# Two graph layers on eight cores: attention tiles at fixed chunks of a block, x1 rows moved to ScalarE, another form of the mask bit test, another order in the tail

### What is the reference?

```python
def l0(user_feat, item_feat, adj, W_item, b_item, W_user, b_user):
    h = item_feat @ W_item.T + b_item
    b = user_feat @ W_user.T + b_user
    return relu(adj @ h + b)

def l1(h, adj, W, a):
    Wh = h @ W                                   # W 128 x 128
    e = leaky_relu(Wh @ a[:128] + (Wh @ a[128:]).T, 0.2)
    attention = softmax(where(adj > 0, e, -9e15), axis=1)
    return elu(attention @ Wh)

x = layernorm(x + l0(x, item_feat, adj, W_item, b_item, W_user, b_user))   # x 10000 x 128, adj 10000 x 10000
x = layernorm(x + l1(x, adj, W, a))
```

### What does the change do?

The 70 evenly spaced slots become chunks 1, 5, 9, 13 and 17 of each block from 4 on (1, 5, 9, 13 in the last), as far as the rows of a tile exist: blocks 4 to 11 get five tiles, the later ones four, together 72, and 7 tiles are left after the last chunk. The x1 rows (a normalization of the z rows, from PSUM) are made by ScalarE's ACTIVATE, one chunk later, with a shift -mean*rstd that VectorE computes; the rows of the last block stay on VectorE. The mask's bit test takes its bit as a per-partition scalar. In the tail one tile stands before the z rows instead of two, and the scores and rows of the last block stand one tile earlier on VectorE.

```diff
 def layer2_slots():
-    lo, hi, n = place(FIRST + 1, 0), place(NB - 1, 16), STEPS - 9
-    slots = {}
-    for b in range(n):
-        g = lo + (hi - lo) * b // (n - 1)
-        slots[g] = b
-    return slots, n
+    slots, b = {}, 0
+    for k in range(FIRST + 1, NB):
+        for c in (1, 5, 9, 13, 17) if k < NB - 1 else (1, 5, 9, 13):
+            if b < TPB * (k - 1):
+                slots[place(k, c)] = b
+                b += 1
+    return slots, b
...
     # TensorE, after the last chunk
             attend(L2_REST)
-            attend(L2_REST + 1)
             z_rows(NB - 1)
-            for b in range(L2_REST + 2, STEPS):
+            for b in range(L2_REST + 1, STEPS):
                 attend(b)
...
     # VectorE
             def scores(batch):
                 dve.wait_ge(deviations, batch + 1)
+                if batch > 0:
+                    dve.wait_ge(rows_made, blocks_of(batch - 1)[-1] + 1)
                 nc.vector.reciprocal(rstd[:, 0:n], std[:, 0:n]).then_inc(rstd_made, 1)
                 dve.wait_ge(rstd_made, batch + 1)
+                if batch < batch_of(NB - 1):
+                    nc.vector.scalar_tensor_tensor(out=row_shift[:, 0:n], in0=mv[:, 0:n, 0], scalar=-1.0, in1=rstd[:, 0:n],
+                                                   op0=ALU.mult, op1=ALU.mult).then_inc(row_shifts_made, 1)
...
-                nc.vector.tensor_tensor(unpacked[:, b % PROBS, :], packed[:, b // BITS, 0:MASK_WORDS],
-                                        bit_of[:, b % BITS:b % BITS + 1].to_broadcast([P, MASK_WORDS]), ALU.bitwise_and).then_inc(mask_unpacked, 1)
+                nc.vector.tensor_scalar(unpacked[:, b % PROBS, :], packed[:, b // BITS, 0:MASK_WORDS],
+                                        bit_of[:, b % BITS:b % BITS + 1], None, ALU.bitwise_and).then_inc(mask_unpacked, 1)
...
                 if k == FIRST:
-                    if 12 <= c < 12 + FIRST:
-                        rows(c - 12)
-                    if c == 15:
+                    if c == 16:
                         own_rows()
                 if k > FIRST:
                     if c == 11:
                         scores(batch_of(k - 1))
-                        rows(k - 1)
                 if g in SLOTS:
                     weigh(SLOTS[g])
-                if g == CHUNKS - 3:
-                    weigh(L2_REST)
+                if g >= CHUNKS - 2:
+                    weigh(L2_REST + g - (CHUNKS - 2))
             k = NB - 1
-            weigh(L2_REST + 1)
             residual(k)
             weigh(L2_REST + 2)
             row_stats(k)
+            scores(batch_of(k))
+            last_rows()
             weigh(L2_REST + 3)
-            scores(batch_of(k))
-            rows(k)
-            weigh(L2_REST + 4)
             ab_columns(batch_of(k))
-            for b in range(L2_REST + 5, STEPS):
+            for b in range(L2_REST + 4, STEPS):
                 weigh(b)
...
     # ScalarE
+            def rows(k):
+                act.wait_ge(row_shifts_made, batch_of(k) + 1)
+                act.wait_ge(scores_made, batch_of(k) + 1)
+                if k == 0:
+                    act.wait_ge(h_product, NCH)
+                if TPB * (k + 1) > RING:
+                    act.wait_ge(step_contracted, TPB * (k + 1) - RING)
+                for t in range(tiles_of(k)):
+                    bank, at = z_of(k, t)
+                    m = tile_slot(k) + t
+                    last = nc.scalar.activation(x1[:, (k * TPB + t) % RING, :], bank[:, at:at + D], ACT.Identity, bias=row_shift[:, m:m + 1],
+                                                scale=rstd[:, m:m + 1])
+                last.then_inc(rows_made, 1)
...
                 if k == FIRST:
+                    if 13 <= c < 13 + FIRST:
+                        rows(c - 13)
                 if k > FIRST:
+                    if c == 12:
+                        rows(k - 1)
```

More of the change, by code:

```diff
@@ L126, in layer2_slots @@
 def layer2_slots():
-    lo, hi, n = place(FIRST + 1, 0), place(NB - 1, 16), STEPS - 9
-    slots = {}
-    for b in range(n):
-        g = lo + (hi - lo) * b // (n - 1)
-        assert g >= place(min(b // TPB + 2, NB - 1) if b >= FIRST_TILES else FIRST + 1, 0) and g not in slots
-        slots[g] = b
-    return slots, n
+    slots, b = {}, 0
[5 more added lines that the diff above has]
+    return slots, b
 SLOTS, L2_REST = layer2_slots()
@@ L201, in two_graph_layers @@
         rstd = sb("rstd", [P, FIRST_TILES])
+        row_shift = sb("row_shift", [P, FIRST_TILES])
         ts = sb("ts", [P, FIRST_TILES, 2])
@@ L252, in two_graph_layers @@
         rstd_made = sem("rstd_made")
+        row_shifts_made = sem("row_shifts_made")
         scores_made = sem("scores_made")
@@ L676, in scores, with last_rows @@
                 last.then_inc(scores_made, 1)
[L678 to L684, removed]
+            def last_rows():
+                k = NB - 1
+                dve.wait_ge(step_contracted, TPB * (k + 1) - RING)
                 for t in range(tiles_of(k)):
```

### What does the profiler show before the change?

How to read it: one execution, slowest core, us unless ns; L and a number is a source line. 1 busy time by engine, 2 the same in 40 slices (tenths; PEclk the granted TensorE clock), 3 DMA queues, 4 the chain that set the end, 5 groups by cost and what they waited for, 6 DMA issues and landing times.

```text
span 1374.2 us, 16130 instructions; the slowest of 8 cores (1363.2 to 1374.2 us)
## 1 busy us (share of the span) xinstructions
PE 1310.1 (95%) x5566; PEld 1001.9 (73%) x5566; DVE 1215.8 (88%) x1522; ACT 992.4 (72%) x1138; POOL 162.6 (12%) x127
## 2 busy tenths in 40 slices
PE   5999999989999999999999999999999999999985
PEld 5766765757777777767777777777777777777872
DVE  4999999899888989879989888988999888999876
ACT  5999998677767767667767676767777767677653
POOL 1111111030210201010102010102020210102010
PEclk9999999999999999999999999999999999999998
DMA  8999999989999999999999999999999999999830
GB/s 256 315 305 325 314 316 279 336 291 325 324 327 306 334 320 329 314 298 308 334 322 313 330 305 328 328 325 301 336 320 335 310 334 295 336 320 331 255 133 20
DMA packets 65746, 416.81 MB, mean 303 GB/s; under 512 B 7454, under 2 KB 9600, under 8 KB 19456
## 3 DMA queue, kind: packets, MB, share of 16 engines
q1 hardware_dynamic: 65664, 415.78, 93.5%
HBM read 415.11 MB, written 0.64 MB: 303 GB/s over the span
## 4 chain that ended last, share of the span: by engine, by line
PE 66%; ACT 12%; DMA 8%; DVE 8%; issue 5%; SPq 1%; DVEq 0%; ACTq 0%
PE bank L471 17%; PE bank L466 17%; PE bank L467 17%; PE bank L518 12%; DMA area_r<-in_adj 8%; ACT adj_hi L892 7%; ACT mask_out L899 4%; DVE adj_lo L588 4%; DVE prob L736 2%; PE bank L502 1%; PE bank L490 1%; DVE area_x L688 1%; ACT h_hi L881 1%; DVE unpacked L720 0%; SPq L359 0%
## 5 line engine op out<-in xcount | busy, mean ns | idle before, releaser
L892 ACT CAST adj_hi<-area_r 128x1024 fp32r<-128x1024 f32 (+2 forms) x800 | 792.4, 1018 | 341.6 <-PE bank L471 208.1
L588 DVE TENSOR_TENSOR adj_lo<-area_r,adj_hi 128x1024 fp32r<-128x1024 f32 (+1 forms) x780 | 927.0, 1227 | 124.2 <-ACT adj_hi L892 109.5
L466 PE MATMUL bank<-adj_hi,h_hi 128*128 128x512 f32 (+1 forms) x1560 | 624.3, 401 | 5.4 <-ACT adj_hi L892 4.9
L467 PE MATMUL bank<-adj_hi,h_lo 128*128 128x512 f32 (+1 forms) x1560 | 599.9, 385 | 0.0
L471 PE MATMUL bank<-adj_lo,h_hi 128*128 128x512 f32 (+1 forms) x1560 | 480.7, 389 | 12.5 <-DVE adj_lo L588 10.4
L471 PEld LDWEIGHTS bank<-adj_lo,h_hi 128*128 128x128 f32 x1560 | 285.2, 188 | 93.9 <-DVE adj_lo L588 40.2
L466 PEld LDWEIGHTS bank<-adj_hi,h_hi 128*128 128x128 f32 x1560 | 293.7, 188 | 72.9 <-ACT adj_hi L892 14.8
L467 PEld LDWEIGHTS bank<-adj_hi,h_lo 128*128 128x128 f32 x1560 | 293.8, 188 | 58.3 <-issue 3.8
L428 POOL TENSOR_TENSOR x_acc<-x_acc,area_x 128x128 f32<-128x128 f32 (+1 forms) x79 | 124.8, 1579 | 1004.5 <-DVE area_x L688 999.5
L518 PE MATMUL bank<-prob,area_x 128*128 128x512 f32 (+2 forms) x474 | 184.3, 526 | 18.2 <-DVE prob L736 17.9
L518 PEld LDWEIGHTS bank<-prob,area_x 128*128 128x128 f32 (+1 forms) x474 | 87.8, 192 | 110.2 <-issue 107.5
(11 more groups left out here) (83 smaller groups left out, 287.4 us busy)
## 6 DMA issues: line engine op xcount, KB each, us to landing
area_r<-in_adj SPq DMA_DIRECT2D x361, 1024.0 KB, 8.5
area_r<-in_adj SPq DMA_DIRECT2D x19, 768.0 KB, 7.1
area_r<-in_adj_end SPq DMA_DIRECT2D x19, 544.0 KB, 4.8
area_x<-in_item_t SPq DMA_DIRECT2D x19, 256.0 KB, 9.9
x_t<-in_x_t SPq DMA_DIRECT2D x19, 256.0 KB, 9.5
area_r<-in_adj_end SPq DMA_DIRECT2D x1, 408.0 KB, 3.0
out<-area_r SPq DMA_DIRECT2D x1, 320.0 KB
out<-area_r SPq DMA_DIRECT2D x1, 256.0 KB
```

Source lines behind the costliest of these rows:

```text
L466: nc.tensor.matmul(acc, h_hi[:, t, :], mine, start=t == 0, stop=False)
L467: nc.tensor.matmul(acc, h_lo[:, t, :], mine, start=False, stop=False)
L588: nc.vector.tensor_tensor(low[rows, b, 0:n], raw[rows, g % RAW, lo:lo + n], adj_hi[rows, b, 0:n].bitcast(F32), ALU.subtract).then_inc(lo_m ...
L892: nc.scalar.copy(adj_hi[:, b, 0:n], raw[:, g % RAW, lo:lo + n]).then_inc(hi_made, 1)
```

### How fast was the old version?

| | |
|---|---|
| time, median of 3 | 1374.12 us (1373.92 to 1374.7) |
| profiled execution, span of its slowest core | 1374.2 us (cores 1363.2 to 1374.2) |
| TensorE busy | 1310.1 us, 95% |
| VectorE busy | 1215.8 us, 88% |
| ScalarE busy | 992.4 us, 72% |
| GpSimd busy | 162.6 us, 12% |
| read from HBM | 415.11 MB, 303 GB/s over the span |
| chain that ended last | TensorE 66%, ScalarE 12%, DMA 8%, VectorE 8%, issue 5% |

### Faster or slower?

The edit saved 0.96% of the run time.

| | before | after |
|---|---|---|
| time, median | 1374.02 us (1371.7 to 1374.7) | 1361.34 us (1361.26 to 1364.4) |
| ratio, 95% interval | | 0.9904 (0.9887 to 0.992) |
| profiled execution, slowest core | 1374.2 us | 1359.6 us |

What follows compares the result with a forecast made beforehand. It took TensorE to bound blocks 4 to 18, with the transfers just behind. Tail -4.7, body +4.2, uneven blocks +3, waits and clock -8.5 summed to -6 us: 1368 us, range 1360 to 1375.

Steps and rivals of the forecast that it cites:

- half of the waits: Blocks 4 to 19: half of TensorE's 17.9 us of waits for VectorE's weights would go, taken as -6 us.
- The clock term: Last block: the lowered granted clock (0.84) after a stall, with its 4.51 us tile, would recover, -2.5 us.
- two tiles more: Body: the two attention tiles that leave the tail come in here, +4.2 us.
- The +3 us for uneven blocks: Later four-tile blocks need about 63.5 us of TensorE but transfers hold them at 64.3 us; +3 us in all, estimated.
- The tail: After the last chunk: two attention tiles leave, 4.20 us a pair plus about 0.5 us of waiting, -4.7 us.
- The strongest other side: Chunk 12: rows delay ScalarE's next split, 16 blocks lose about 0.7 us each; 1379 us; slower given 0.14.
- one common term: Waits and clock together, -8.5 us, credited jointly to slots that leave chunk 11 free and rows moved to ScalarE.
- the sum: Whole kernel: tail -4.7, body +4.2, uneven blocks +3, waits and clock -8.5, giving -6 us.

### Why was the prediction wrong: the mechanism held, the wait was sized at half, and the rows on ScalarE got credit that they did not earn beside the new slots?

The forecast was 6 us faster (1368 us, range 1360 to 1375); measured was 12.7 us (1374.02 to 1361.34 us). The main cause of the gain is the placement of the attention tiles. With the slots and the tail order alone, everything else as before, the kernel takes 1353.11 us against 1368.35 us on the same chip, 15.2 us less and a ratio of 0.9887, at least as much as the whole change (0.9904). It works in two ways: no tile stands any more in the chunk in which VectorE also makes the x1 rows, or in the one behind it, and two tiles moved out of the tail. The first is the larger. The tail got 5.0 us shorter, but the same two tiles cost about 4.2 us in the blocks (a pair takes 4.20 us in the tail before), so their move leaves about 1 us.

**What the collision is.** A tile on TensorE needs weights that VectorE makes, and in chunk 11 VectorE first makes the scores and the four x1 rows. In the kernel before, VectorE's timeline in block 8, chunk 11, where one of the evenly spaced tiles happened to fall (start us, us, instruction):

```profile
602.94 0.17 DVE L665 RECIPROCAL rstd<-std 128x4 f32<-128x4 f32 x1
603.15 0.23 DVE L673 TENSOR_TENSOR ts<-bank,rstd 128x4 f32<-128x4 f32 x2
603.30 1.36 DVE L688 TENSOR_SCALAR area_x<-bank,mv,rstd 128x128 f32<-128x128 f32 x4
604.57 0.48 DVE L720 TENSOR_TENSOR unpacked<-packed,bit_of 128x313 uint32<-128x313 uint32 x1
604.96 1.71 DVE L736 SCALAR_TENSOR_TENSOR prob<-area_f,c_col,unpacked 128x1250 f32<-128x1250 f32 x1
```

and what TensorE does meanwhile (timeline, then stretches: busy us of PE, PEld, DVE, ACT, POOL, clock, DMA share, GB/s):

```profile
603.45 0.63 PE L471 MATMUL bank<-adj_lo,h_hi 128*128 128x512 f32 x2
606.82 4.03 PE L518 MATMUL bank<-prob,area_x 128*128 128x512 f32 x6 [2.74 <-DVE prob L736]
```

```profile
604.00:606.00 2.00, 0.08 (x1) 0.00 (x0) 2.00 (x5) 0.72 (x2) 1.18 (x2) 1.00 1.01 307
606.00:608.00 2.00, 1.18 (x2) 0.63 (x3) 2.00 (x3) 1.59 (x2) 1.92 (x2) 0.77 0.94 336
608.00:610.00 2.00, 2.00 (x3) 0.67 (x2) 2.00 (x3) 0.00 (x0) 1.70 (x2) 0.50 0.37 139
```

The last product of the chunk ends at 604.08 us; the tile starts at 606.82 us, when rows, bit test (of the next tile) and weights are through. This is the slowest core, and its wait of 2.74 us is the longest of the eight: here the split in front of the rows was late too, behind a transfer that landed at 599.56 us, while the other seven cores wait 1.67 to 1.90 us in this chunk. After this wait the granted clock is 0.50, which is 1.2 of 2.4 GHz, and the tile takes 4.03 us, where one that follows at once takes 2.26 us. The transfers fall to 139 GB/s behind it. The prediction read the mechanism right: it named these waits (17.9 us, 15 times), the chunk, and the loss of clock.

**The step that failed: half of the waits.** The prediction took 6 us of waits, as "half of the waits", and 2.5 us of clock out of blocks 4 to 19. Half of 17.9 us would have been 9.0 us; where 6 came from it does not say. Measured over eight cores, TensorE's idle time in blocks 4 to 18 went from 10.9 to 2.0 us (-8.9) and in block 19 from 4.5 to 3.2 us (-1.3), and the clock gave back 1.5 us in block 19 and 0.4 us in block 8 (the length of the block times what its granted clock lacks to 1.00): 12.1 us instead of 8.5. The clock term was about right, the waits were 10.2 us instead of 6. In blocks 4 to 18 all but the odd wait is gone, because the wait depends on which chunk a tile stands in and the new slots never stand in 11 or 12; there was no reason for a half. Blocks 4 to 19 as a whole were forecast at -1.3 us (two tiles more, uneven blocks, waits and clock) and measured at -6.8 us.

**The +3 us for uneven blocks.** The later blocks, with four tiles, were to be held at 64.3 us by the transfers, since a stretch before had shown 326 GB/s. But that stretch was one in which TensorE set the pace, so 326 was no ceiling: after the change the transfers reach 328 to 330 GB/s over 60 us, and the four-tile blocks last 63.8 to 64.6 us with 1.2 us of idle time in all seven together. So the term was about +1.2 us (already counted in the 2.0 us of idle time above). It is smaller still with the rows back on VectorE: there the seven blocks idle for 0.3 us, and last 63.7 us on average against 65.7 us with five tiles, nearly the whole tile less.

**The tail.** Forecast was -4.7 us for two tiles fewer; measured were 22.7 us before and 17.7 us after, -5.0. Right.

**The strongest other side.** A time of 1379 us was feared if ScalarE, at the head of the chain, is held by the rows in chunk 12, at 0.7 us in each of 16 blocks. The mechanism is real, the size is not: it is 0.33 us a block in blocks 4 to 18 and 1.6 us in block 19, of which block 3 gives 1.6 us back. In all, with the rows put back on VectorE and all else as in the kernel after, the time falls from 1356.92 to 1352.0 us on one chip, so the rows on ScalarE cost 4.9 us with these slots. ScalarE in block 8 after, then VectorE's weights and TensorE in chunk 13:

```profile
605.97 1.50 ACT L932 ACTIVATE area_x<-bank,row_shift,rstd 128x128 f32<-128x128 f32 x4
607.35 4.16 ACT L889 CAST adj_hi<-area_r 128x1024 fp32r<-128x1024 f32 x4
611.52 1.28 ACT L943 ACT_TABLE_LOAD   x1
```

```profile
611.50 1.51 DVE L738 SCALAR_TENSOR_TENSOR prob<-area_f,c_col,unpacked 128x1250 f32<-128x1250 f32 x1
```

```profile
612.51 0.61 PE L473 MATMUL bank<-adj_lo,h_hi 128*128 128x512 f32 x2
613.15 2.34 PE L520 MATMUL bank<-prob,area_x 128*128 128x512 f32 x6
```

The four rows take 1.50 us, the next four splits run back to back instead of waiting for TensorE, VectorE gets the splits of chunk 13 later, and its tile's weights come later too. With the rows on VectorE the same place reads

```profile
606.61 1.51 DVE L735 SCALAR_TENSOR_TENSOR prob<-area_f,c_col,unpacked 128x1250 f32<-128x1250 f32 x1
```

```profile
608.28 0.62 PE L471 MATMUL bank<-adj_lo,h_hi 128*128 128x512 f32 x2
608.74 2.26 PE L518 MATMUL bank<-prob,area_x 128*128 128x512 f32 x6
```

There the weights are done at 608.12 us, 0.62 us before the tile starts; here they are done at 613.01 us and the tile starts 0.14 us behind them. From the last two products to the tile it is 0.46 us there and 0.64 us here, the tile takes 2.26 us there and 2.34 us here, and the whole chunk lasts 4.66 us against 4.90 us. In this chunk none of this shows as idle time: the profile counts TensorE as busy for 59.99 of 60 us in the kernel after. Only the length of the chunk tells it. Of the 5.0 us in blocks 4 to 18, 0.8 us is idle time (1.7 against 1.0 us).

**How the parts add up.** The two parts that matter undo the same wait, so their gains do not add. With the even slots, moving the rows to ScalarE alone gains 8.0 us (1368.35 to 1360.31). With the new slots it loses 4.9 us. With tiles put at chunks 3, 7, 11, 15, 19, so that every block from 4 on has a tile in the chunk with the rows, the kernel takes 1400.26 us with the rows on VectorE and 1370.65 us with them on ScalarE (that one with the new bit test as well). The times of one pair are from one chip. The prediction gave the rows' move and the slots one common term and so could not see that one of them was enough, and the other a cost.

**The bit test.** Slots and tail alone are at 0.9887 (0.987 to 0.9903), the same with the new bit test at 0.9874 (0.9858 to 0.9891), on another chip. The intervals overlap; whether it gains anything in time is left open. On VectorE it takes 418 ns instead of 488.

**Block 3.** It got 1.7 us shorter, which was not in the sum. With the rows put back on VectorE it is 68.3 us against 66.7 us, so this part comes from ScalarE: with the rows on VectorE it makes those of three blocks in three chunks running there.

### What carries over to other kernels?

Where one engine paces a loop and another prepares its input in a queue of mixed jobs, look at idle time by position in the period and not by its sum: here 7.9 of 10.9 us stood in chunks 11 and 12 of the six blocks that had a tile there. Move the jobs apart before moving one to another engine; the second cost 4.9 us once the first was done. And take a rate for a ceiling only from a stretch in which nothing else set the pace.

### What did the runs show of the hardware?

VectorE and GpSimd slow each other when the rows are added up. In the kernel before, over eight cores, the weights take 1515 ns (median) alone and 1719 ns beside GpSimd's addition, and the split 1220 ns alone and 1471 ns where an addition runs all along. So the collision fed itself: the rows that delayed the weights also started the addition that made them 0.2 us longer. GpSimd's addition takes 1579 ns on average before, 1307 ns with the new slots and the rows on VectorE, and 907 ns in the kernel after; why it is that short with the rows on ScalarE was not tried. The Trainium skill, GPSIMD Engine Reference, section 1 (Specifications), says that GpSimd's SBUF interfaces are shared with VectorE, with contention where a VectorE instruction has two SBUF inputs or runs in a two-port mode; the weights and the split, with two inputs each, agree with it.

The bit test is slowed as well, in both forms, and the order of starts matters. As an operation of two tensors (slots and tail alone, cores 4 to 7) it takes 479 ns alone and 740 ns in 62 of the 72 cases beside an addition (28 of 122 in the kernel before, on eight cores); as one with a per-partition scalar (the kernel after) it takes 378 ns alone and 579 ns in 127 of 143. Where the addition began after the bit test, neither was slowed. The form of two tensors agrees with the rule; why the other is slowed was not tried.

A stall costs more than its idle time. A tile that starts after a wait takes 2.34 us (median) where one that follows at once has 2.26 us, and a chunk 11 with 1.68 us of idle time lasts 6.57 us where a chunk with a tile and no wait lasts 4.66 us: 1.91 us.
